# A selective scan over 256 tokens: one pass in chunks of two channel tiles in place of two passes of 128 tokens

### What does this kernel compute?

```python
proj = jnp.einsum('blh,he->bel', input_states, W_in)
hidden, gate = jnp.split(proj, 2, axis=1)
x = lax.conv_general_dilated(hidden, conv_kernel, ...)   # 4 taps, per channel
hidden = jax.nn.silu(x + conv_bias[None, :, None])
hs_ble = hidden.transpose(0, 2, 1)
ssm_p = jnp.einsum('ble,ed->bld', hs_ble, W_x)
dt, Bm, Cm = jnp.split(ssm_p, [TR, TR + N], axis=-1)
dts = jax.nn.softplus(jnp.einsum('blr,re->ble', dt, W_dt) + b_dt)
dA = jnp.exp(dts[..., None] * A[None, None])
dBu = dts[..., None] * Bm[:, :, None, :] * hs_ble[..., None]
def step(state, inp):
    a, bu, c = inp
    state = a * state + bu
    y = jnp.einsum('ben,bn->be', state.astype(dtype), c)
    return (state, y)
...
y = (scan_out + hidden * D[None, :, None]) * jax.nn.silu(gate)
return jnp.einsum('bel,eh->blh', y, W_out)
```

### What was edited?

All 256 tokens go through one scan pass without a carry: a chunk is one state of two channel tiles over 256 tokens, so there are 32 chunks of the same 128x512 as before. Both halves of a state are transposed into a bank each (`h_bank0`, `h_bank1`) and summed into one `y_bank` each. The states whose sum goes over ScalarE and TensorE are 12 of 16, for both halves. The first stage (input projection, convolution, dt, B and C) works on 256 columns at once. B of HIST is multiplied by the core's flag (0 on the cores of a first half). The layer-0 steps of both halves follow the scan. The orders of all four engines, the bank list and the number of warming products (WARM: products on zeros issued ahead of a step) are new. Only one `work` bank is left beside 3 for dA; banks of the scan are reused once their own last reader is done, not after the second half's gating.

```diff
-DA_RING, DBU_RING, ST_RING, HC_RING, H_BANKS = 2, 4, 4, 2, 2
-LAG = 2
-SCAN_STEPS = N + LAG + 1
-WORK = 3
+PAIRS = ET // 2
+CHUNKS = N * PAIRS
+DA_RING, DBU_RING, ST_RING, HC_RING = 3, 4, 4, 3
+B_EDGES = (0, 2, 6, 11, 16)
+WORK = 1
...
-ACT_STATES = {HIST: (1, 3, 5, 7), OWN: (1, 3, 5, 7)}
+VEC_STATES = (3, 7, 14, 15)
+ACT_STATES = tuple(n for n in range(N) if n not in VEC_STATES)
...
-    scan = [step for g in UNITS for step in [("skip", g, 0)] + [("scan", g, k) for k in range(SCAN_STEPS)]]
+    scan = [("skip", u, 0) for u in UNITS] + [("scan", 0, k) for k in range(CHUNKS + 1)]
+    sums = [("sum", u, n) for n in range(N) for u in UNITS]
+    at = sums.index(("sum", OWN, VEC_STATES[-2])) + 1
+    sums[at:at] = [("join", u, 0) for u in UNITS]
...
 WARM = {
-    ('U0_0', 0): 1,
-    ('att', 0): 1,
-    ('cT', 1): 4,
-    ('gate', 1): 8,
-    ('hid0', 0): 6,
-    ('hid1', 0): 1,
-    ('hig', 1): 1,
-    ('kv', 0): 3,
+    ('hid0', 0): 13,
     ('ss', 1): 7,
-    ('x1T', 1): 1,
-    ('x3T', 1): 2,
-    ('x5T', 1): 18,
-    ('yT', 0): 2,
+    ('x1T', 0): 5,
+    ('x1T', 1): 9,
+    ('x5T', 1): 15,
+    ('yT', 0): 5,
 }
...
-            sp.wait_ge(su["yg_ready"][OWN], 1)
+            sp.wait_ge(s["h_full"], 2 * N)
             load_parts((FFN1,))
...
+                if stage == "scan" and k < CHUNKS:
+                    n, j = k // PAIRS, k % PAIRS
...
+                    gp.tensor_tensor(dbu[:, k % DBU_RING], du[:, 2 * j:2 * j + 2, :],
+                                     b_rows[:, n:n + 1, :].to_broadcast([P, 2, L]), ALU.mult).then_inc(s["dbu_ready"], 1)
...
                 if first_after_scan:
-                    pe.wait_ge(su["yg_ready"][OWN], 1)
+                    pe.wait_ge(*scan_over(i))
...
+                if stage == "scan" and k > 0:
+                    n, j = (k - 1) // PAIRS, (k - 1) % PAIRS
+                    pe.wait_ge(s["scan_done"], k)
+                    for g in UNITS:
+                        if j == 0 and n > 0:
+                            pe.wait_ge(*state_read(n - 1, g))
+                        elif j == 0 and before_scan[H0 + g]:
+                            pe.wait_ge(work_read[H0 + g], before_scan[H0 + g])
+                        for i in range(2):
+                            e = 2 * j + i
+                            last = transpose(h_bank[g][:, e * P:(e + 1) * P],
+                                             st[:, (k - 1) % ST_RING, i, g * P:(g + 1) * P])
+                        if j == PAIRS - 1:
+                            last.then_inc(s["h_full"], 1)
+                        elif g == OWN:
+                            last.then_inc(s["st_half"], 1)
+                if stage == "sum" and k in ACT_STATES:
+                    pe.wait_ge(s["hc_done"], hc_at[k, u])
+                    mm(y_bank[u][:, :], ident[:, :], hc[:, (hc_at[k, u] - 1) % HC_RING, :], start=False,
+                       stop=(k == ACT_STATES[-1])).then_inc(s["hc_used"], 1)
...
-                    A(hc[:, (at - 1) % HC_RING, :], h_bank[(u * N + n) % H_BANKS][:, :], ACT.Copy,
-                      scale=c_cols[:, u, n:n + 1]).then_inc(s["hc_done"], 1)
+                    A(hc[:, (at - 1) % HC_RING, :], h_bank[u][:, :], ACT.Copy,
+                      scale=c_cols[:, u, k:k + 1]).then_inc(s["hc_done"], 1)
...
+                if stage == "scan" and k < CHUNKS:
+                    n, j = k // PAIRS, k % PAIRS
+                    dve.wait_ge(s["dA_ready"], k + 1)
+                    dve.wait_ge(s["dbu_ready"], k + 1)
...
+                    V.tensor_tensor_scan(st[:, k % ST_RING].rearrange("p t l -> p (t l)"),
+                                         dA[k % DA_RING].rearrange("p t l -> p (t l)"),
+                                         dbu[:, k % DBU_RING].rearrange("p t l -> p (t l)"), 0.0, ALU.mult, ALU.add)\
+                        .then_inc(s["scan_done"], 1)
```

More of the change, by code:

```diff
@@ L283, in decoder @@
         hs = sb("hs", [P, ET, L])
[L284 to L287, removed]
+        dt = sb("dt", [P, L])
+        za = sb("za", [P, ET, L])
+        dts = sb("dts", [P, ET, L])
+        du = sb("du", [P, ET, L])
         b_t = sb("b_t", [2 * N, L])
[L289 to L292, removed]
         c_cols = sb("c_cols", [P, LT, N])
@@ L346, in bank @@
             return ctx.enter_context(nc.psum_tensor(name, [P, 512], F32))
[L350 to L354, removed]
+        work = [bank(name) for name in BANK_NAMES]
+        dA = [work[DA0 + i][:, :].rearrange("p (t l) -> p t l", t=2) for i in range(DA_RING)]
+        h_bank = work[H0:H0 + 2]
+        y_bank = work[Y0:Y0 + 2]
         loaded = [sem(f"loaded{i}") for i in range(PARTS)]
@@ L372, in decoder @@
         use, uses = {}, [0] * BANKS_ALL
-        before_scan, after_scan = [0] * BANKS_ALL, set()
-        next_bank = iter("".join(BANK))
-        scanning = scanned = False
+        before_scan, after_scan = [0] * BANKS_ALL, []
+        next_bank = iter(BANK)
+        scanning = False
         for stage, u, k in pe_order:
             scanning |= stage in ("skip", "scan")
-            scanned |= (stage, u, k) == ("out", OWN, 3)
             for n in BANKS.get((stage, k), []):
[L380 to L386, removed]
+                i = next(next_bank)
+                first = scanning and WORK <= i < 8 and not any(j == i for j in after_scan)
+                if first:
+                    after_scan.append(i)
+                use[n, u] = i, uses[i], first
                 uses[i] += 1
@@ L407, in read, with state_read, scan_over @@
             return work_read[use[n, u][0]], use[n, u][1] + 1
[L410 to L416, removed]
-        sum_at = {key: i + 1 for i, key in enumerate(sums)}
[L418 to L428, removed]
+        hc_at = {key: i + 1 for i, key in enumerate((n, u) for n in ACT_STATES for u in UNITS)}
+        sums = [(n, u) for n in VEC_STATES[:-1] for u in UNITS] + [("join", u) for u in UNITS] + \
+            [(VEC_STATES[-1], u) for u in UNITS]
+        sum_at = {key: i + 1 for i, key in enumerate(sums)}
+        def state_read(n, u):
+            if n in ACT_STATES:
+                return s["hc_done"], hc_at[n, u]
+            return s["acc_done"], sum_at[n, u]
+        def scan_over(i):
+            if i < H0:
+                last = CHUNKS - 1 - (CHUNKS - 1 - (i - DA0)) % DA_RING
+                return s["scan_done"], last + 1
+            if i < Y0:
+                return state_read(N - 1, i - H0)
+            return s["acc_done"], sum_at["join", i - Y0]
         def columns(u):
@@ L651, in _ @@
-                if stage == "pre" and k == 2:
-                    t = claim("z", u)
+                    for c in range(ET):
+                        if c % 2 == 0:
+                            pe.wait_ge(s["hs_ready"], c // 2 + 1)
+                        last = mm(t[:, 0:L], w_x[:, c, 0:TR], hs[:, c, :], start=(c == 0), stop=(c == ET - 1))
+                    fill(last, "dt", 0)
+                if stage == "bc":
+                    t = claim("bc", 0)
+                    pe.wait_ge(loaded[SSM], part_size[SSM])
+                    pe.wait_ge(s["hs_ready"], PAIRS)
+                    fill(product(t[0:2 * N], 0, lambda c: w_x[:, c, TR:TR + 2 * N], lambda c: hs[:, c, :], ET, L), "bc", 0)
@@ L654, in _ @@
+                if stage == "z":
+                    t = claim(f"z{k}", 0)
                     pe.wait_ge(loaded[SSM], part_size[SSM])
                     pe.wait_ge(s["ones_ready"], 1)
-                    for f in range(ET):
-                        mm(t[:, f * P:(f + 1) * P], b_dt[:, f * P:(f + 1) * P], ones_row[:, :], start=(f == 0), stop=False)
-                    pe.wait_ge(*read("dt", u))
-                    for f in range(ET):
-                        last = mm(t[:, f * P:(f + 1) * P], w_dt[:, f * P:(f + 1) * P], dt[:, u, :], start=False,
-                                  stop=(f == ET - 1))
@@ new lines, in _ @@
+                    pe.wait_ge(*read("dt", 0))
+                    for i in range(2):
+                        f = 2 * k + i
+                        last = mm(t[:, i * L:(i + 1) * L], w_dt[:, f * P:(f + 1) * P], dt[:, :], start=False, stop=(i == 1))
+                    fill(last, f"z{k}", 0)
+                if stage == "cT":
+                    t = claim("cT", 0)
+                    pe.wait_ge(loaded[IDENT], part_size[IDENT])
+                    pe.wait_ge(*read("bc", 0))
+                    for i in UNITS:
+                        last = nc.tensor.transpose(t[:, i * 2 * N:(i + 1) * 2 * N], b_t[:, i * P:(i + 1) * P],
+                                                   ident[0:2 * N, 0:2 * N])
+                    fill(last, "cT", 0)
@@ L701, in _ @@
                     for e in range(ET):
-                        mm(y_bank[:, e * P:(e + 1) * P], hs[:, e, u * P:(u + 1) * P], skip_diag[:, e, :],
+                        mm(y_bank[u][:, e * P:(e + 1) * P], hs[:, e, u * P:(u + 1) * P], skip_diag[:, e, :],
                            start=(e == 0), stop=False)
-                if stage == "scan" and 0 < k <= N:
```

(146 more changed lines are left out.)

255 lines of the change are left out of this document (87 added, 168 removed).

### What did one profiled run look like?

One profiled execution on the slowest core, in us unless ns is written; L12 is line 12 of the kernel. 1 busy time (PEld: TensorE's weight loads), 2 busy tenths in 40 slices (PEclk: granted clock), 3 DMA queues, 4 the chain that ended last, 5 costly groups with the idle time before them and its releaser, 6 DMA issues.

```text
span 178.1 us, 2367 instructions; the slowest of 8 cores (174.1 to 178.1 us)
## 1 busy us (share of the span) xinstructions
PE 146.0 (82%) x710; PEld 107.0 (60%) x710; DVE 127.9 (72%) x294; ACT 81.8 (46%) x221; POOL 58.4 (33%) x100
## 2 busy tenths in 40 slices
PE   6599999849578764847479999999999987989990
PEld 5496789324265542624247667777768886944870
DVE  0067149999999999999999999939771486626403
ACT  2055979868777987456681212421332121021300
POOL 1005059968889358545930011100010211200001
PEclk9999999987957999786966999999999999998886
DMA  3795293899998100000000569900000000000000
GB/s 88 175 264 187 40 134 89 216 228 292 313 296 290 48 0 0 0 0 4 0 4 0 43 193 327 308 17 2 0 0 0 4 0 0 0 0 0 4 0 29
DMA packets 8414, 16.02 MB, mean 90 GB/s; under 512 B 1009, under 2 KB 4945, under 8 KB 8018
## 3 DMA queue, kind: packets, MB, share of 16 engines
q1 hardware_dynamic: 8402, 15.87, 33.0%
HBM read 15.72 MB, written 0.15 MB: 89 GB/s over the span
## 4 chain that ended last, share of the span: by engine, by line
PE 34%; DVE 26%; issue 21%; DMA 8%; ACT 3%; SPq 3%; POOL 2%; DVEq 1%; POOLq 0%
PE work L575 10%; DVE scan_space L1076 9%; PE work L616 7%; PE dA L575 6%; DVE acc L1091 5%; DMA w_in<-in_w_in 4%; PE h_bank L575 3%; PE h_bank L546 3%; DMA scan_space<-b_dram 3%; SPq L443 3%; PE work L546 2%; DVE row L925 2%; DVE m L1035 2%; DVE bst L919 1%; POOL rstd L477 1%
## 5 line engine op out<-in xcount | busy, mean ns | idle before, releaser
L860 ACT ACTIVATE dA<-dts,a_neg 128x127 f32<-128x127 f32 x128 | 39.4, 355 | 12.4 <-DVE scan_space L1076 12.1
L521 POOL TENSOR_TENSOR scan_space<-du,scan_space 128x512 f32<-128x512 f32 x32 | 40.5, 1269 | 12.1 <-DMA scan_space<-b_dram 6.8
L1076 DVE TENSOR_TENSOR_SCAN scan_space<-dA,scan_space 128x512 f32<-128x512 f32 x32 | 38.5, 1212 | 2.6 <-POOL scan_space L521 2.5
L546 PE MATMUL h_bank<-ident,scan_space 128*128 128x128 f32 x128 | 24.4, 328 | 17.6 <-DVE acc L1091 8.5
L546 PEld LDWEIGHTS h_bank<-ident,scan_space 128*128 128x128 f32 x128 | 17.7, 169 | 31.1 <-DVE acc L1091 16.5
L477 POOL TENSOR_TENSOR rstd<-var,mhalf 128x1 f32<-128x1 f32 x11 | 6.0, 550 | 74.2 <-DVE var L921 74.2
L557 PE MATMUL work<-warmth 128*128 128x128 f32 x106 | 16.3, 306 | 2.1 <-POOL warmth L479 1.0
L557 PEld LDWEIGHTS work<-warmth 128*128 128x128 f32 x106 | 14.9, 218 | 2.7 <-DVE r L1163 1.0
L1091 DVE SCALAR_TENSOR_TENSOR acc<-h_bank,c_cols,acc 128x512 f32<-128x512 f32 x22 | 16.1, 730 | 0.2
L616 PE MATMUL work<-wd,h_t 128*128 128x256 f32 x56 | 13.1, 379 | 0.0
L1005 DVE SCALAR_TENSOR_TENSOR cv<-work,channel,cv 128x128 f32<-128x128 f32 (+3 forms) x18 | 4.9, 341 | 10.4 <-ACT cv L807 10.4
(11 more groups left out here) (227 smaller groups left out, 252.1 us busy)
## 6 DMA issues: line engine op xcount, KB each, us to landing
scan_space<-b_dram SPq DMA_DIRECT2D x8, 256.0 KB, 6.3
wu<-in_wu SPq DMA_DIRECT2D x5, 352.0 KB, 10.9
wd<-in_wd SPq DMA_DIRECT2D x4, 384.0 KB, 12.3
wg<-in_wg SPq DMA_DIRECT2D x4, 352.0 KB, 10.3
scan_space<-in_wg SPq DMA_DIRECT2D x1, 1280.0 KB, 8.6
scan_space<-in_wu SPq DMA_DIRECT2D x1, 1280.0 KB, 11.9
scan_space<-in_wd SPq DMA_DIRECT2D x1, 1280.0 KB, 15.5
w_in<-in_w_in SPq DMA_DIRECT2D x2, 256.0 KB, 4.8
```

Of the source, the lines that this page charges most:

```text
L521: gp.tensor_tensor(tile, du[:, u], b_rows[:, u, k:k + 1, :].to_broadcast([P, ET, P]), ALU.mult).then_inc(s["dbu_ready"], 1)
L546: return nc.tensor.transpose(dst, src, ident[:, :])
L860: last = A(dA[i % DA_RING][:, t, 1:P], dts[:, u, t, 1:P], ACT.Exp, scale=a_neg[:, t, k:k + 1])
L1076: V.tensor_tensor_scan(st[:, i % ST_RING].rearrange("p t l -> p (t l)"), dA[i % DA_RING].rearrange("p t l -> p (t l)"), dbu[:, i % DBU_RIN ...
```

### How fast was the old version?

| What | Before |
|---|---|
| Median of 3 runs | 180.85 us (179.34 to 181.22) |
| Span of the profiled execution, slowest core (core 7) | 178.1 us |
| Spans of the 8 cores | 174.1 to 178.1 us |
| TensorE matmul busy | 146.0 us (82%) |
| VectorE busy | 127.9 us (72%) |
| ScalarE busy | 81.8 us (46%) |
| GpSimd busy | 58.4 us (33%) |
| Mean granted TensorE clock, core 7 | 0.911 of full |

### What did the forecast say?

VectorE was taken to bound the old scan stage, with TensorE full in the ffn behind it. From 180.85 us, -20 for the scan, +3 for the first stage and +9 for layer 0 gave 173 us, range 164 to 184.

### Did it help?

New time over old: 1.0313, so slower.

The changed kernel took 185.67 us (median of 4 runs, 185.58 to 189.77) against 180.2 us before in the same session: ratio 1.0313, 95% interval 1.023 to 1.0395, so 3% slower. The forecast was 173 us. The ranges given here cover every run, while the ratios leave out runs in a slower state of the chip, such as the one of 189.77 us.

What follows compares the result with a forecast made beforehand.

Steps and rivals of the forecast that it cites:

- What bounds the stages: Kernel before: VectorE bounds the two scan passes with their sums, some 73 us; behind them the ffn keeps TensorE full.
- The scan stage, 20 us forecast: Scan passes with their sums: some 73 us before, about 53 us after the change, a gain of 20.
- three engines busy for about 48 us each: Scan stage loads: VectorE about 48 us, ScalarE 46, TensorE 55 at the old clocks or some 40 at full clock.
- their coupling: Scan stage: three engines near 48 us, coupled through one bank for each half, give about 53 us.
- the assumed 460: ScalarE in the scan stage: 460 ns for an exponential of 255 columns, 64 of them making 29.5 us.
- the 31 forecast: TensorE in the scan stage: 24 additions into the sum bank, two pieces of 0.64 us each, about 31 us.
- The first stage, 3 us forecast: Stage ahead of the scan: working on 256 columns starts the scan 3 us later.
- Layer 0, 9 us forecast: Behind the scan: TensorE waits for normalizations, attention and output projection; about 14 us return, less some ffn, taken as 9.
- The subtraction: Layer 0: a few us of ffn that begins no earlier, taken off the about 14 us that return, leaving 9.
- The layer-1 tail unchanged: Layer 1, at the kernel's end: no change in time.
- The way to the slower end: Bank coupling keeps a chunk at 2.3 us while layer 0's latency comes back whole: about 190 us; chance of slower 0.14.

### Why was the prediction wrong?

**What the change did, and its main cause.** It made the kernel slower, 185.67 us for 180.2, although the scan stage shrank by 27.0 us. The main cause is layer 0's place behind the scan: from the gated sum to the end of layer 0's ffn the kernel took 19.9 us more (60.4 for 40.5). Put alone into the kernel before, that placing cost 13.4 us (193.11 for 179.73), after the 8.4 us by which it shortened the scan stage there. The second cause is the order at the start. The first scan came at 38.8 us for 25.8; with the input projection put back ahead of kv and gram, two products of the context for layer 0's attention, and nothing else, the changed kernel took 178.65 us, 7.0 us less and 1.3% below the kernel before. So the order alone turns a small gain into the loss. No run has the new scan with layer 0 placed otherwise.

The prediction's sum was -20 for the scan stage, +3 for the first stage and +9 for layer 0. The traces give -27.0, +13.0 and +19.9, with -0.5 for layer 1: +5.4 us on the profiled spans.

**What bounds the stages (right).** The prediction had VectorE as the limit of the old scan stage and TensorE as the limit of the ffn behind it. VectorE was busy for 72.23 of the 73.6 us of the one, TensorE for 40.40 of the 40.5 us of the other.

**The scan stage, 20 us forecast (right in kind, too small).** It gave 27.0 us. Scans kept their size (1206 ns for 1212). The forecast had three engines busy for about 48 us each and 5 us more for their coupling, 53 in all; the stage took 46.6. VectorE was busy for 43.9 of them and is still the limit, TensorE for 41.2, ScalarE for 40.8, so both terms were too high: the loads by 4 us and more, the coupling by 2 (46.6 less 43.9 is 2.7). ScalarE's exponential over 255 columns took 478 ns for the assumed 460. The Trainium skill, "ScalarE: Activation LUTs", section "What ACT_TABLE_LOAD costs", gives a fixed 186 ns, 93 ns for each pointer operand and 0.833 ns a column; by that an estimate of 491 ns, close to the trace. TensorE's 48 pieces took 24.5 us for the 31 forecast. Its mean granted clock was 0.96 in this stage against 0.84 before; scaled by these two, the 31 us would be about 27, an estimate, so the clock explains the larger part. The coupling through one bank for each half cost TensorE's transposes 4.4 us of waiting in all. Not all of the gain is the new scan's: with layer 0 alone moved behind it, the old scan stage took 65.2 us for 73.6. So about 8 of the 27.0 us come from what moved out and about 19 from the new chunks and the new split of the sums, an estimate that holds if the two add up.

**The first stage, 3 us forecast (the first step that failed).** The prediction said that the first stage on 256 columns starts the scan 3 us later, and put the order of the steps and the warming products at nothing. The first scan came 13.0 us later. 12.1 us of that lie ahead of the projection: TensorE waits 9.7 us for the context's load, does kv and gram, then 4.9 us of warming, and starts the projection at 18.1 us for 6.0. The changed kernel's order list begins with kv and gram, and the warming list in the diff names 13 products for the projection. Two runs show the cost: without the 13 warming products the kernel took 3.9 us less, with the projection first 7.0 us less. The second gained 11.4 us at the projection but 7.5 at the scan, because kv, gram and the gate product then stood in front of the B and C product, the gate product at half clock (3.65 us for 1.98). The remaining 5.5 us are left over with the projection first; how much of them the 256 columns cost by themselves isn't separated. The medians over the eight cores say the same: the first scan at 25.8 us before, 37.2 in the changed kernel, 31.2 with the projection first.

**Layer 0, 9 us forecast (the second step that failed: right mechanism, half the size).** The prediction named the wait: about 14 us of output projection, attention and three normalizations come back, "less a few us of ffn that begins no earlier". The first ffn product came 17.7 us behind the gated sum, where it used to come 7.1 us ahead of it. The subtraction was of the wrong sign: at its gated sum the kernel before had already done some 5 us of ffn products, which now stand behind the sum as well. And the clock was left out: on the slowest core the ffn began at the lower clock, 2.74 us for the first products and 1.45 at the full one. Taking the attention out of both kernels separates waiting from work: 12.0 us came off the changed kernel and 6.3 off the kernel before. Of the 12.0, 9.2 are a shorter wait (8.5 us for 17.7) and 3.0 the clock; of the 6.3, 3.8 were gained inside the scan stage.

**The layer-1 tail unchanged (right).** 37.7 us for 38.2.

**The way to the slower end.** It was seen as a scan that keeps 2.3 us for each chunk plus a latency that comes back whole. The latency did come back whole. The chunks fell to 1.35 us (38.8 to 80.8 us for 31 of them), so the scan gained more than forecast. The late start, which was in neither case, decided the sign.

### What carries over to other kernels?

A stage that is made shorter also gives up what it hid: before work is moved behind it, ask how long the engine that bounds the next stage will have nothing to do, and count from the moment its first large product ran before. Where each engine has a fixed order, read the first steps of the new order against the first loads to land: one product whose data comes late holds all that stands behind it. Warming products are free only while the engine would wait anyway; put behind a wait, 4.9 us of them cost 3.9.

### What did the runs show of the hardware?

TensorE's clock fell on some cores although the engine was not left idle for long at a time. On the slowest core of the changed kernel, between 85.4 and 103.1 us, it was busy for 12.58 of 17.7 us, warming products included, with no single wait over 1.2 us. The clock was at its upper level for nearly all of that stretch (0.98 on average), and the ffn products that followed ran at the lower one. From 90 to 120 us on that core (length; busy us of TensorE's products, its weight loads, VectorE, ScalarE and GpSimd; granted clock; DMA share; GB/s):

```profile
90.00:100.00 10.00, 7.22 (x48) 6.09 (x46) 6.62 (x21) 2.90 (x6) 1.67 (x3) 1.00 0.76 303
100.00:110.00 10.00, 8.42 (x19) 5.01 (x20) 6.32 (x24) 1.96 (x8) 1.10 (x2) 0.66 0.00 0
110.00:120.00 10.00, 10.00 (x39) 6.56 (x38) 5.12 (x21) 2.29 (x7) 0.55 (x1) 1.00 0.00 1
```

Core 0 of the same execution has the same 17.7 us from gated sum to ffn with 12.56 us of work in them, and its clock did not fall:

```profile
80.60:98.30 17.70, 12.56 (x76) 10.36 (x77) 11.69 (x35) 4.23 (x8) 2.52 (x5) 1.00 0.57 224
...
98.30 1.45 PE L526 MATMUL h_bank<-wg,xsT 128*128 128x360 f32 x4 [0.56 <-ACT xsT L720]
```

Core 2 was spared too; on the other six the first ffn products took 2.74 us. So the price of the wait can be paid after it, by the first dense products, 3.0 us on the slowest core, and whether it is paid differs between cores that did the same work. The Trainium skill, "TensorE: Matmul & The Clock Gate", section "What's actually happening", has the lower level as the default, which activity releases. The trace agrees on the two levels and the release: by 110 us the dense products run at full clock again.
